# Two windowed-attention layers as one program, with the two sequences a slot apart

### Which function is being tuned?

```python
# B = 2 sequences of a core, N = 256 tokens, DIM 128, HEADS 8, DIM_HEAD 64, WINDOW 64, HID 341, DEPTH 2
def _layer(x, wqkv, qs, ksc, wo, lg, lb, w1, b1, w2, b2):
    h = shift_token(x)                       # the upper 64 features come from the token before
    q, k, v = split(h @ wqkv, 3)             # to 8 heads of 64
    q, k = l2norm(q) * qs, l2norm(k) * ksc   # t / max(||t||, 1e-12), over a head's 64 features
    q, k = rotary_xpos(q, k)                 # t * cos * scale + rotate_half(t) * sin * scale
    o = local_attention(q, k, v)             # softmax(8 q k + mask) v, keys i - 64 .. i
    x = x + o @ wo
    h = shift_token(x)
    h = (h - mean(h)) / sqrt(var(h) + 1e-05) * lg + lb
    a, g = split(h @ w1 + b1, 2)
    return x + (a * gelu(g)) @ w2 + b2

def l0_ffn(x):                               # x = layernorm(x) on entry; its result is added to the residual
    for l in range(DEPTH):
        x = _layer(x, *weights[l])
    return x
```

### Which lines change?

`l0_ffn` becomes one program, `windows_stage`, for the opening norm and both layers, with no meeting of the engines in it. The work is ordered by slots: (layer 0, sequence 0), (layer 0, sequence 1), (layer 1, sequence 0), (layer 1, sequence 1). The mix, norm and MLP of a slot are placed between the rounds of the next slot, and the projection of slot s + 1 behind the output of slot s - 1. Banks 2 and 3 hold the scores, 4 and 5 the maxima, 6 the values (one buffer each); banks 0, 1 and 7 go round among all other products. The sums of squares of a group go to 32 rows of one bank, so that the four groups share one clip, one Ln and one Exp; a second product with `head_spread` then broadcasts them. The low copy of group 0 moves from POOL to ScalarE, and the adds of sequence 0's groups 1 to 3 from VectorE to POOL.

```diff
-def window_attention_stage(k, name, src, y, w, tables, shifted):
+def windows_stage(k, name, w):
...
-    sq = [pairs(take(4 * BANK), 4) for _ in seqs]
+    sq = [pairs(take(4 * BANK), 4)] * BATCH
...
+    root = [take(BANK) for _ in seqs]
...
-    own_bank = [[k.psum[:, n, :] for n in places] for places in ((2, 3, 4, 5), (0, 1, 6, 7))]
-    sbank, mbank = k.psum[:, 2:4, :], [k.psum[:, 4:6, :], k.psum[:, 0:2, :]]
-    tbank = [m[:, :, 320:448] for m in mbank]
-    obank = [k.psum[:, 6 + n, :] for n in range(2)]
...
+    score_bank, max_bank, value_bank = k.psum[:, 2:4, :], k.psum[:, 4:6, :], k.psum[:, 6, :]
+    turn_bank = max_bank[:, :, 320:448]
+    free_banks = (0, 1, 7)
...
-            def sum_squares(b, g):
-
-
-                pe.wait_ge(squares[b].sem, squares[b].at(f"sq{g}"))
-                pe.matmul(own_bank[b][g], k.c64["head_sum"], sq[b][:, g, :], start=True, stop=True)\
-                    .then_inc(projected[b].sem, 1)
...
+            def sum_squares(at):
+
+                to = bank("ss", at, 0) if at == (0, 0) else freed("ss", at, 0)
+                pe.wait_ge(squares[at].sem, squares[at].at("sq3"))
+                for g in groups:
+                    last = pe.matmul(to[rows(g), :], head_sum, sq[at[1]][:, g, :], start=True, stop=True)
+                last.then_inc(projected[at].sem, 1)
+
+            def broadcast(at, pair):
+
+                to = [freed("bc", at, g) for g in pair]
+                pe.wait_ge(squares[at].sem, squares[at].at("exp"))
+                for g, own in zip(pair, to):
+                    pe.matmul(own, spread[rows(g), :], root[at[1]][rows(g), :], start=True, stop=True)\
+                        .then_inc(projected[at].sem, 1)
...
             def maxima(n):
...
-                if n < 2:
-                    pe.wait_ge(rotated[n].sem, rotated[n].at("clip1" if n else "clip3"))
-                else:
-                    pe.wait_ge(shifts_in.sem, shifts_in.at(n - 2))
...
+                if n:
+                    pe.wait_ge(shifts_in.sem, shifts_in.at(n - 1))
...
             def values(n):
...
-                    pe.wait_ge(normalized.sem, normalized.at(n - 2))
...
+                if n:
+                    pe.wait_ge(normalized.sem, normalized.at(n - 1))
...
+            for what in ("center", "var"):
+                for b in seqs:
+                    enter(what, b)
+            first, second = slots[0], slots[1]
             for g in groups:
-                project(0, g)
...
+                project(first, g)
+            sum_squares(first)
+            project(second, 0)
+            project(second, 1)
+            broadcast(first, (0, 1))
             maxima(0)
...
+            for s in (1, 2, 3):
+                n, own, past = 4 * s, slots[s], slots[s - 1]
                 scores(n)
...
+                values(n - 1)
+                maxima(n + 1)
+                broadcast(own, (2, 3))
+                project_values(own)
+                turn(n + 1)
+                mix(past)
+                scores(n + 1)
+                center(past)
+                maxima(n + 2)
+                values(n)
+                variance(past)
+                turn(n + 2)
+                scores(n + 2)
+                maxima(n + 3)
+                values(n + 1)
+                turn(n + 3)
+                for part in range(3):
+                    hidden(past, part)
+                scores(n + 3)
+                output(past)
+                values(n + 2)
+                if s < 3:
+                    after = slots[s + 1]
+                    for g in groups:
+                        project(after, g)
+                    sum_squares(after)
+                    broadcast(after, (0, 1))
+                    maxima(n + 4)
+                    turn(n + 4)
+            values(15)
+            mix(slots[3])
+            center(slots[3])
+            variance(slots[3])
+            for part in range(3):
+                hidden(slots[3], part)
+            output(slots[3])
...
+            def inverse_norms(at):
+                own = root[at[1]]
+                act.wait_ge(rotated[at].sem, rotated[at].at("clip"))
+                act.activation(own, own, ACT.Ln, scale=TINY_SCALE).then_inc(squares[at].sem, 1)
+                act.wait_ge(squares[at].sem, squares[at].at("ln"))
+                act.activation(own, own, ACT.Exp, scale=-0.5, bias=half_ln).then_inc(squares[at].sem, 1)
...
+            def gates(at):
+                layer, b = at
+                k.load_table(act, GELU_SET)
+                for n, width in enumerate(widths):
+                    act.wait_ge(summed[at].sem, summed[at].at(f"m{n}"))
+                    act.activation(hid[b][n][0:width, :], bank("m", at, n)[0:width, 0:SEQ], ACT.Gelu,
+                                   bias=lw[layer]["b_act"][0:width, n:n + 1]).then_inc(looked[at].sem, 1)
+                k.load_table(act, EXP_LN)
...
+            for s in (1, 2, 3):
+                n, own, past = 4 * s, slots[s], slots[s - 1]
                 exponential(n)
...
+                reciprocal(n - 1)
+                keep_values(own)
+                shifts(n + 1)
+                exponential(n + 1)
+                square(past)
+                reciprocal(n)
+                deviation(past)
+                shifts(n + 2)
+                exponential(n + 2)
+                reciprocal(n + 1)
+                shifts(n + 3)
+                gates(past)
+                exponential(n + 3)
+                reciprocal(n + 2)
+                if s < 3:
+                    after = slots[s + 1]
+                    copy_square(after, 0)
+                    copy_square(after, 1)
+                    inverse_norms(after)
+                    low(after)
+                    shifts(n + 4)
...
+            for at in slots:
+                pool.wait_ge(cleared.sem, cleared.at(11 if at[0] else 7))
+                sine(at, 0)
+                sine(at, 1)
+                add(at, 1)
+                low(at, 1)
+                sine(at, 2)
+                add(at, 2)
+                sine(at, 3)
+                add(at, 3)
+                low(at, 2)
+                low(at, 3)
...
-def l0_ffn(k, name, w):
-
-    norm_stage(k, f"{name}_ln", k.X, [(k.Y, None, None)], True, "eps5", shifted=k.H)
...
-    for layer in range(2):
...
-        window_attention_stage(k, f"{s}_attn", k.H, k.Y, lw, tables, k.H)
-        norm_stage(k, f"{s}_norm", k.H, [(k.Z, lw["lg"], lw["lb"])], True, "eps5", next_table=GELU_SET)
-        gated_mlp_stage(k, f"{s}_mlp", k.Z, [128, 128, 85], lw["w_lin"], lw["w_act"], lw["b_lin"], lw["b_act"],
-                        lw["w_out"], ACT.Gelu, GELU_SET, k.Y, k.X if layer else k.Y, lw["b_out"],
-                        shifted=None if layer else k.H)
...
-    g["head_sum"] = (feature[:, None] // 64 == feature[None, :] // 64).astype(f)
+    g["head_sum"] = (feature[:, None] // 64 == np.arange(32)[None, :] % 2).astype(f)
+    g["head_spread"] = (feature[:, None] % 32 == feature[None, :] // 64).astype(f)
...
-        l0_ffn(k, f"ffn{n}", weights.get("l0_ffn"))
+        windows_stage(k, f"ffn{n}", weights.get("l0_ffn"))
```

More of the change, by code:

```diff
@@ L1290, in window_attention_stage @@
     half = [pairs(take(4 * BANK), 4) for _ in seqs]
-    cos_w, sin_w = take(BANK), take(BANK)
+    root = [take(BANK) for _ in seqs]
+    cos_w, sin_w = ([take(BANK) for _ in layers] for _ in range(2))
     qkb_flat = [k.arena.take_bf16(8 * SEQ) for _ in seqs]
@@ L1332, in project_values @@
-            def project_values(b):
-                if b == 0:
-                    pe.wait_ge(rotated[1].sem, rotated[1].at("clip3"))
-                else:
[L1337 to L1347, removed]
-                if n < 2:
-                    pe.wait_ge(rotated[n].sem, rotated[n].at("clip1" if n else "clip3"))
-                else:
-                    pe.wait_ge(shifts_in.sem, shifts_in.at(n - 2))
+            order = iter(uses)
@@ new lines, in project @@
+            def project(at, g):
+                layer, b = at
+                if at == (0, 0):
+                    to = bank("g", at, g)
+                else:
+                    to = freed("g", at, g)
+                if layer:
+                    pe.wait_ge(added[0, b].sem, added[0, b].at("shifted"))
+                else:
+                    pe.wait_ge(entered["dve"].sem, entered["dve"].at(f"z{b}"))
+                for m in range(2):
+                    own = m * 512 + g * 128
+                    last = pe.matmul(to[:, m * SEQ:(m + 1) * SEQ], lw[layer]["wqkv"][:, own:own + 128],
+                                     k.H[:, tok(b, SEQ)], start=True, stop=True)
+                last.then_inc(projected[at].sem, 1)
@@ new lines, in project_values, with maxima @@
+            def project_values(at):
+                layer, b = at
+                for c in range(2):
+                    last = pe.matmul(freed("v", at, c), k.H[:, bass.ds(b * SEQ + c * 128, 128)],
```

(166 more changed lines are left out.)

456 lines of the change are left out of this document (260 added, 196 removed).

### What does the profiler show before the change?

One profiled execution on the slowest core, in us unless ns is written; L12 is line 12 of the kernel. 1 busy time (PEld: TensorE's weight loads), 2 busy tenths in 40 slices (PEclk: granted clock), 3 DMA queues, 4 the chain that ended last, 5 costly groups with the idle time before them and its releaser, 6 DMA issues. The chain is left out here.

```text
span 1014.5 us, 15602 instructions; the slowest of 8 cores (1003.7 to 1014.5 us)
## 1 busy us (share of the span) xinstructions
PE 782.1 (77%) x5820; PEld 525.8 (52%) x5820; DVE 557.1 (55%) x885; ACT 509.1 (50%) x940; POOL 295.5 (29%) x217
## 2 busy tenths in 40 slices
PE   3777368878867897797588778878688699676896
PEld 2443135655655465455454446536463387533785
DVE  1672489999943853863343583594264243254235
ACT  2444377878833653553535354554444382233740
POOL 0366078888820550370010171172001000000000
PEclk9878657997878997897989899899789899889899
DMA  9400111011010300300000110120310020000110
GB/s 279 149 2 1 59 47 34 25 29 41 7 69 32 84 2 0 83 2 1 0 1 1 46 39 1 36 49 1 127 45 1 2 84 1 1 0 2 39 47 11
DMA packets 20235, 37.46 MB, mean 37 GB/s; under 512 B 3904, under 2 KB 15808, under 8 KB 19392
## 3 DMA queue, kind: packets, MB, share of 16 engines
q1 hardware_dynamic: 20160, 36.46, 12.0%
HBM read 25.37 MB, written 1.61 MB: 27 GB/s over the span
## 5 line engine op out<-in xcount | busy, mean ns | idle before, releaser
L2667 POOL TENSOR_TENSOR arena<-arena 128x1024 f32<-128x1024 f32 x56 | 130.8, 2355 | 61.4 <-ACT arena L2577 61.2
L2650 DVE TENSOR_TENSOR_SCAN arena<-banks,arena 128x1024 f32<-128x1024 f32 x64 | 142.3, 2273 | 8.1 <-ACT banks L2571 7.3
L1637 POOL TENSOR_TENSOR arena<-arena 128x512 f32<-128x512 f32 x32 | 51.7, 1615 | 114.1 <-DMA arena<-arena 114.0
L2571 ACT ACTIVATE banks<-banks 128x1020 f32<-128x1020 f32 x64 | 64.5, 1008 | 29.7 <-PE banks L2485 28.9
L2485 PE MATMUL banks<-arena 128*128 128x255 bf16 x256 | 48.6, 324 | 30.3 <-DVE arena L2650 28.9
L442 DVE TENSOR_REDUCE arena<-banks 128x4 f32<-128x1024 f32 (+1 forms) x48 | 49.8, 1046 | 37.3 <-PE banks L429 31.5
L1140 ACT ACTIVATE arena<-banks,arena 128x256 f32<-128x256 f32 x128 | 56.2, 474 | 25.5 <-PE banks L1099 25.4
L2577 ACT COPY arena<-banks 128x512 f32<-128x512 f32 x112 | 60.6, 598 | 10.9 <-PE banks L2503 10.8
L203 ACT ACTIVATE arena<-banks 128x256 f32<-128x256 f32 x30 | 11.5, 384 | 106.9 <-PE banks L184 106.3
L2503 PE MATMUL banks<-arena,w_ssm_scan 96*128 96x256 bf16 x256 | 48.5, 323 | 17.2 <-ACTq L2165 13.3
L1099 PE MATMUL banks<-Z,arena 128*128 128x256 f32 x256 | 60.8, 396 | 0.0
(11 more groups left out here) (311 smaller groups left out, 1648.8 us busy)
## 6 DMA issues: line engine op xcount, KB each, us to landing
arena<-arena SPq DMA_DIRECT2D x48, 128.0 KB, 2.3
arena<-in_l_ffn SPq DMA_DIRECT2D x1, 4197.0 KB, 12.9
arena<-scratch_g SPq DMA_DIRECT2D x16, 256.0 KB, 5.3
w_l_ffn<-in_l_ffn SPq DMA_DIRECT2D x1, 3863.5 KB, 34.5
arena<-in_term_picks SPq DMA_DIRECT2D x2, 1536.0 KB, 13.3
arena<-arena SPq DMA_DIRECT2D x32, 64.0 KB, 2.0
w_l_attn_a<-in_l_attn_a SPq DMA_DIRECT2D x1, 1573.5 KB, 14.1
w_ssm_scan<-in_ssm_scan SPq DMA_DIRECT2D x1, 1545.5 KB, 23.8
```

Source lines behind the costliest of these rows:

```text
L1637: pool.tensor_tensor(half[b][:, g, :], half[b][:, g, :], sin_w, ALU.mult).then_inc(sides[b].sem, 1)
L2571: act.activation(bank, bank, ACT.Exp).then_inc(decayed.sem, 1)
L2650: dve.tensor_tensor_scan(own(n), line(decay_bank[n % 2]), own(n), 0.0, ALU.mult, ALU.add)\
L2667: pool.tensor_tensor(four(h[par][:, m * 1024:m * 1024 + 1024]), four(buffer_of(t, n)), Bs[par].unsqueeze(1).to_broadcast([128, 4, SEQ]), A ...
```

### How long did it take before?

| | us |
|---|---|
| median of 3 runs (1014.24 to 1076.58) | 1018.85 |
| the profiled execution, its own time | 1016.33 |
| its span on the slowest core (the others 1003.7 to 1011.7) | 1014.5 |
| PE busy in the span | 782.1 (77%) |
| VectorE (DVE) busy | 557.1 (55%) |
| ScalarE (ACT) busy | 509.1 (50%) |
| GpSimd (POOL) busy | 295.5 (29%) |
| first `l0_ffn` block, from its opening norm to its last addition | 320.9 to 487.3 |

### What happened to the run time?

Slower: a run takes 1.7% more time than it did.

The changed kernel takes 1036.68 us (median of 4 runs, 1033.59 to 1075.15), against 1021.17 us (median of 4 runs) for the kernel before in the same comparison: the ratio is 1.0168, with a 95% interval of 1.0134 to 1.0202. It is slower by 1.7%, outside the range that was given; whether by more than 2% the interval leaves open.

What follows compares the result with a forecast made beforehand. Nothing single bounds the block: latency chain, PE-bound rounds, partly slow-clocked tail. Norm 5.8, chain 15, rounds 22, three slots of about 25, two bare chains of 12, tail 17: 159 against 166, two blocks saving 14; 1005 us expected, 985 to 1030.

Steps and rivals of the forecast that it cites:

- moved work at full clock: In each of the three later slots of a block: 8 us of work moved in from the tails, priced at full clock.
- norm and opening chain: Start of a block: opening norm 5.8 us, then project-to-turn latency chain 15 us, down from 18.0.
- first slot's rounds: Rounds of layer 0, sequence 0, the first slot of a block: 22 us.
- second slot and a bare chain: Layer 0, sequence 1: a slot of about 25 us, plus an uncovered layer-1 opening chain of 12.
- third slot and a bare chain: Layer 1, sequence 0: a slot of about 25 us, plus the second uncovered opening chain of 12.
- fourth slot and lone tail: Layer 1, sequence 1: a slot of about 25 us, plus a 17 us tail for a lone sequence.
- Two layers take 160.8 us: Window block before the change: its two layers take 160.8 us, beside an opening norm of 5.8.
- The change hides three of a block's four tails.: Mix, norm and MLP tails (two sequences, two layers): three run within the other sequence's rounds, 8 us of moved work each.
- The opening chain stands bare twice: At layer turns: a second layer's projection waits for its first layer's sum, PE has nearly nothing else; 12 us each.
- Maxima and values have one buffer instead of two.: In the rounds: single buffers make a plain round grow by up to a microsecond of waits.
- Some 3 us off a chain of 18.0: Opening chain: quarter sums of squares and two Ln and Exp instead of eight save some 3 us of 18.0.
- The strongest way to the other side: Every round waits on single buffers, bare chains cost 18 us, clocks fall after idle: block 176, kernel 1038; slower 0.15.

### Why was the prediction wrong?

**The outcome and its cause.** I forecast 1005 us and the kernel took 1036.68, a ratio of 1.0168 (1.0134 to 1.0202) to the kernel before. The two executions of `l0_ffn` (the blocks) became 21.8 us longer together, from 322.8 to 344.6. The cause is the bare chain at each layer turn: a sequence's second layer starts from its first layer's sum, and at that point TensorE has next to nothing of the other sequence left to do. With that dependence alone taken away (layer 1's queries and keys made from the block's input, so of other data, and projected some rounds earlier) the blocks became 21.6 us shorter and the kernel came level with the old one, at a ratio of 0.9981 (0.9925 to 1.0038). About half of that cost is the chain's own length and half comes through TensorE's clock: with TensorE's idle stretches filled by products that nobody reads, so that the granted clock was nearly full in all three kernels, the interleaved blocks took 328.3 us together, those without the dependence 317.7, and the old ones 316.6.

**The step that failed: "moved work at full clock", 159 us a block against 166.** The sum priced the moved work at the full clock and put no half clock behind the bare chains, and it set that block against an old one as measured, with its loss to the half clock in it. The runs showed 17.1 and 17.7 us lost to the half clock in the two new blocks, against 13.9 and 3.4 in the old ones. The clock was in my rows, at 0.58 and 0.79 for the old tails; I took it as a loss that the change would remove, and did not ask where it would arise anew. Against the terms of the sum (medians; "filled" is the changed kernel with unread products in opening, turns and end, cores 4 to 7):

| term, us | forecast | block 1, block 2 | filled |
|---|---|---|---|
| norm and opening chain | 20.8 | 22.9, 24.0 | 21.5, 21.1 |
| first slot's rounds | 22 | 24.5, 25.9 | 25.9, 25.9 |
| second slot and a bare chain | 37 | 38.9, 39.1 | 37.3, 37.4 |
| third slot and a bare chain | 37 | 40.6, 40.4 | 38.2, 38.2 |
| fourth slot and lone tail | 42 | 43.4, 44.9 | 41.0, 41.7 |
| block | 159 | 170.4, 174.2 | 163.9, 164.4 |

Both blocks took 26.6 us more than the forecast's 318. Filling the idle stretches took 16.3 us of that away. Of the 10.3 that are left at a nearly full clock, the first slot's rounds are 7.8. On the other side of the comparison, the old blocks took 164.9 and 157.9 us, not 166 twice, and with their idle stretches filled 158.2 and 158.4: at the full clock the forecast's own 159 us was no gain over them. ("Two layers take 160.8 us" is a small misreading; from 326.7 to 487.3 it is 160.6.)

**"The change hides three of a block's four tails."** This happened, and at the price in the sum: TensorE's work in a tail of two sequences is about 15.5 us at full clock, so 8 us for one. But TensorE was idle for only 7.4 to 8.5 us of such a tail; the rest is work that has to be done anyway, and its work at full clock is the same 120 to 121 us a block in both kernels. Over both blocks the tails' idle fell from 32.4 to 14.2 us. Against it stand the turns, with 25.2 us of idle where the openings of the second layers had 7.6 (those had both sequences' products to do), and a first slot and an opening with more idle too: 12.1 against 6.5 and 16.7 against 12.5 us. The later rounds gave 3.0 us back. The sum is 6.1 us more idle, not less.

**"The opening chain stands bare twice", at 12 us each.** The mechanism was right, and its price was nearly right at a full clock: a slot with its bare chain took 37.3 to 38.2 us against 37 when the waits were filled. As the kernel ran it took 38.9 to 40.6, because the 6.3 us of idle in each turn bring the half clock down on the rest of it and on the rounds behind.

**"Maxima and values have one buffer instead of two."** The three rounds of a later slot have 0.5 us of idle together (1.9 with the turns filled) where the old kernel's last rounds had none: less than the microsecond a round that I allowed for. The first slot is the one stretch that stayed far above its term, with 6.1 us of idle against 3.3 in the old kernel. On core 7 the largest part of it is waits of the transposes (L1436) for VectorE's row maxima (total, times, longest):

```profile
PE banks L1436 <- DVE arena L1785: 3.3, 2, 1.8
```

Whether the single buffers have a part in that was not tested alone, and the cause of the first slot's 4 us stays open.

**"Some 3 us off a chain of 18.0" by the quarter sums.** The opening came out at 22.9 to 24.0 us against a sum of 20.8 for norm and chain, so this gain did not show there. The quarters are not what made the kernel slower either: with full sums put back in the interleaved program its blocks went from 344.6 to 377.0 us together.

**"The strongest way to the other side"** (every round waits, the chains cost 18 us, the clock falls behind each idle stretch; 176 us a block, 1038 us) describes what happened, but for the rounds. I gave "slower" 0.15 and "within 2%" 0.52; the measured ratio lies within 2%, with the end of its interval just beyond.

**The clock.** The granted clock fell to half (1.2 for 2.4 GHz) within each of the 32 turns (four on each core) and stayed there for 10.2 or 13.7 us, though no single wait in a turn is over 2.31 us. When the turns' waits were filled these stretches went away altogether. The Trainium skill, page "TensorE: Matmul & The Clock Gate", section "HAM oscillation — how this bites in real kernels", tells of waits for DMA between bursts of products that make the next burst run cold. The filled turns agree that waits between bursts do this: the loss to the half clock in the turns and the rounds behind them fell from 16.1 us to nothing. Yet those stretches became only 6.7 us shorter, as part of the slow work had lain beneath waits for other engines. In time, the ratio fell from 1.0168 to 1.0106 with the turns filled, and to 0.9995 with opening and end filled as well.

### What carries over to other kernels?

Before interleaving two chains to hide a stretch, count the idle time of the busiest engine in it, and what a slow clock costs it there, and not its length: that is the most it can give. Price both sides at the same clock: a new schedule summed at the full clock against an old one measured with its slow stretches promises a gain that may only be the clock's. Then look for the place where the next layer starts from the end of the last: a schedule that keeps only two sequences, one slot apart, leaves each of them bare there, while two run side by side cover each other. An idle stretch of TensorE costs itself and also a part of the slow clock behind it.

### What did the runs show of the hardware?

- In each turn, with its four waits of 0.98 to 2.31 us between bursts, TensorE's granted clock fell to half for 10.2 or 13.7 us, on all eight cores. Unread bf16 products of 320 columns in the waits kept it full.
- In the old kernel the loss to the half clock in the same block differed much between its two passes, 13.9 and 3.4 us, in one execution. It differed between cores too: on three of the eight the second pass lost 10.1 to 12.1 us.
- Four 32-column products next to each other in the array run nearly at once. One block's groups in the old and in the new kernel (busy time, mean ns of one instruction, idle before):

```profile
L1329 PE MATMUL banks<-arena,w_l_ffn 128*128 128x512 f32 x32 | 16.8, 650 | 0.0
```

```profile
L1393 PE MATMUL banks<-arena,w_l_ffn 128*32 128x512 f32 x32 | 4.3, 603 | 5.7 <-ACT arena L1617 4.5 <-DVE arena L1777 1.2
L1401 PE MATMUL banks<-arena,w_l_ffn 32*128 32x512 f32 x32 | 11.0, 769 | 5.9 <-ACT arena L1624 4.6 <-ACT arena L1614 1.3
```

The sums fell from 16.8 to 4.3 us, with the clock not the same in both. At the full clock two full products took 1.88 us and four quarter ones 1.07:

```profile
331.96 1.88 PE L1329 MATMUL banks<-arena,w_l_ffn 128*128 128x512 f32 x4
```

That is a factor of about 3.5. The Trainium skill, page "TensorE: Matmul & The Clock Gate", section "Measured speedup vs the span model", has 3.07 for four tiles over the rows and 2.38 for three over the columns; four over the columns come out above both here. The broadcast takes most of the gain back, at 11.0 us, and TensorE's work stays nearly as it was. What fell is the load of ScalarE and VectorE: on core 4, with full sums put back, they were busy 92.2 and 93.9 us in the first block, against 77.5 and 80.8 with the quarters.
